# Mixes placed behind the joined maxima, one unit's rests subtracted on GpSimd, and a beginning with its loads and layout transfers in another order

**Trace summary.** How to read it: one execution, slowest core, us unless ns; L and a number is a source line. 1 busy time by engine, 2 the same in 40 slices (tenths; PEclk the granted TensorE clock), 3 DMA queues, 4 the chain that set the end, 5 groups by cost and what they waited for, 6 DMA issues and landing times.

```text
span 372.9 us, 6067 instructions; the slowest of 8 cores (366.6 to 372.9 us)
## 1 busy us (share of the span) xinstructions
PE 343.8 (92%) x1723; PEld 234.1 (63%) x1723; DVE 247.0 (66%) x543; ACT 166.0 (45%) x331; POOL 266.4 (71%) x352
## 2 busy tenths in 40 slices
PE   6888799989989999999999999999997999979994
PEld 2556478745656676757675767576854756665652
DVE  3869973388459836984698469846966666834642
ACT  1440622544255426542655264526454653518441
POOL 7646627768867987787779767976798567672770
PEclk9999989989999999999999999999999999989999
DMA  6884387001950294029501950194039400000002
GB/s 145 253 219 125 92 180 190 2 0 31 228 139 0 66 215 92 0 51 218 127 4 29 229 110 0 21 223 99 0 104 224 99 0 2 1 0 2 0 28 85
DMA packets 18672, 33.89 MB, mean 91 GB/s; under 512 B 4048, under 2 KB 11216, under 8 KB 18640
## 3 DMA queue, kind: packets, MB, share of 16 engines
q1 hardware_dynamic: 17632, 32.28, 37.2%
q10 hardware_dynamic: 1008, 1.23, 1.3%
HBM read 7.22 MB, written 1.05 MB: 22 GB/s over the span
## 4 chain that ended last, share of the span: by engine, by line
PE 69%; DVE 8%; DMA 7%; SPq 5%; issue 4%; POOL 3%; ACT 2%; ACTq 1%; DVEq 0%
PE y_ps L652 15%; PE g_ps L618 9%; PE st_ps L638 8%; PE st_ps L639 7%; PE g_ps L587 7%; PE g_ps L684 6%; DMA k<-parts 5%; PE g_ps L599 4%; PE g_ps L659 4%; DMA out_acc<-x 2%; PE g_ps L694 2%; SPq L525 2%; DVE parts L967 2%; PE g_ps L702 2%; PE g_ps L710 2%
## 5 line engine op out<-in xcount | busy, mean ns | idle before, releaser
L1131 POOL TENSOR_TENSOR acc_sb<-acc_sb,p_sb 128x512 f32<-128x512 f32 (+3 forms) x154 | 153.0, 1025 | 28.9 <-PE y_ps L652 28.9
L853 ACT ACTIVATE p_sb<-st_ps 128x512 f32<-128x512 f32 (+3 forms) x160 | 73.7, 468 | 106.6 <-PE st_ps L639 93.5
L638 PE MATMUL st_ps<-q,k 128*128 128x512 f32 (+1 forms) x192 | 75.7, 395 | 1.3 <-ACT p_sb L853 1.0
L618 PE MATMUL g_ps<-k,q 128*128 128x384 f32 (+3 forms) x192 | 63.1, 374 | 7.3 <-DMA k<-parts 3.2
L1008 DVE CUSTOM_DVE_ANT_0 masked<-g_ps,mask_b 128x256 bf16<-128x256 f32 (+3 forms) x128 | 61.0, 499 | 9.7 <-PE g_ps L618 8.9
L639 PE MATMUL st_ps<-q,k 65*128 65x512 f32 (+1 forms) x192 | 67.5, 352 | 0.0
L1012 DVE TENSOR_REDUCE far_low<-g_ps 128x1 f32<-128x384 f32 (+1 forms) x64 | 41.7, 651 | 24.2 <-PE g_ps L618 24.2
L652 PE MATMUL y_ps<-p_sb,v 128*64 128x512 f32 (+3 forms) x320 | 56.6, 472 | 0.0
L618 PEld LDWEIGHTS g_ps<-k,q 128*128 128x128 f32 (+1 forms) x192 | 35.8, 192 | 30.1 <-issue 15.8
L1118 POOL TENSOR_SCALAR_AFFINE_SELECT p_sb<-p_sb 128x128 f32<-128x128 f32 x112 | 35.1, 329 | 21.4 <-ACT p_sb L853 20.9
L994 DVE TENSOR_TENSOR out_acc<-g_ps,out_acc 128x512 f32<-128x512 f32 x32 | 22.0, 686 | 37.2 <-PE g_ps L684 37.2
(11 more groups left out here) (112 smaller groups left out, 514.4 us busy)
## 6 DMA issues: line engine op xcount, KB each, us to landing
k<-parts SPq DMA_DIRECT2D x84, 128.0 KB, 3.9
q<-parts SPq DMA_DIRECT2D x28, 256.0 KB, 4.1
q<-parts SPq DMA_DIRECT2D x32, 128.0 KB, 3.7
w_raw<-wqk SPq DMA_DIRECT2D x7, 256.0 KB, 4.3
out_acc<-x SPq DMA_DIRECT2D x4, 256.0 KB, 5.8
wv_raw<-wv SPq DMA_DIRECT2D x4, 256.0 KB, 5.4
wo_sb<-wo SPq DMA_DIRECT2D x1, 1024.0 KB, 6.4
k<-parts SPq DMA_DIRECT2D x16, 64.0 KB, 2.5
```

Of the source, the lines that this page charges most:

```text
L618: done(e, mm(g[:, 0:width], q_sb[s][0:rows, 0, h, P * t:P * t + P], k1[s][0:rows, h, lo:lo + width], start=True, stop=True))
L638: mm(st, k1[s][:, h, P * j:P * j + P], q_sb[s][:, 0, h, q], start=True, stop=False)
L853: A(probs(e.n), st_ps[e.n % 2][:, c0:HALF], ACT.Exp, scale=SCALE).then_inc(S["exp_done"], 1)
L1131: tt(a, a, probs(e.n), ALU.add).then_inc(S["acc_done"], 1)
```

**Old kernel.**

| | before |
|---|---|
| time, median of 3 runs | 375.53 us |
| the profiled execution: its time, and the span of its slowest core | 374.62 us, 372.9 us |
| spans of the 8 cores | 366.6 to 372.9 us |
| TensorE (PE) matmuls busy | 343.8 us, 92% |
| VectorE (DVE) busy | 247.0 us, 66% |
| ScalarE (ACT) busy | 166.0 us, 45% |
| GpSimd (POOL) busy | 266.4 us, 71% |
| PE busy from 0 to 80 us | 67.8 us |
| PE busy from 100 to 260 us | 156.3 us |
| PE busy from 300 to 373 us | 63.4 us |

**Reference program.**

```python
x = L0_attn_x                                  # 8 x 1024 x 256, f32, one batch row for each core
xn = _layernorm(x)                             # mean and variance over 256, eps 1e-5
# attention, H = 16 heads of 64
proj = xn @ W_in.T + b_in                      # W_in 3072 x 256: q, k, v
q, k, v = heads of proj                        # each 16 x 1024 x 64
q, k = rope(q), rope(k)                        # rotation by the position, halves of 32
att = softmax(causal(q @ k.T / 8))             # each head 1024 x 1024
y = (att @ v) joined over heads                # 1024 x 1024
attn = y @ W_out.T + b_out                     # W_out 256 x 1024
# mixing network
x_prev = xn shifted by one row, row 0 zero
xr = mu_r * xn + (1 - mu_r) * x_prev
xk = mu_k * xn + (1 - mu_k) * x_prev
ffn = sigmoid(xr @ W_r) * (square(relu(xk @ W_k)) @ W_v)
return x + attn + ffn
```

**Modification.**

- `slot`: the joined far maxima (`far_row`) go from place 2a to 2b in slot 1 and to 2c in slots 6 and 7; the output projection of quarter 0 of the unit before goes behind the value products; the events of the mixing network get other steps and places (the mixes `ffx` from one step behind to two and three), and its last quarter begins a step earlier.
- `beginning`: one value projection stands before the first maxima, the near maxima are cut in two groups of four with the rests `lo(1, 0)` between them, and the nine `warm` matmuls behind the first 22 are gone.
- The rests of unit 1 (`lo`) go from VectorE to GpSimd, those of unit 2's weights (`wlo`) go from VectorE to GpSimd too; the fourth layer norm tile of each half goes from GpSimd to VectorE, and each tile has a signal of its own.
- The output weights `wo` (1 MB) and `bo` are loaded behind the far layout DMAs; the second far layout of both heads is issued by ScalarE's queue on a semaphore of its own.
- `ending`: the output projection of quarter 0, out of slot 7, stands behind the last sum, and all stores behind it.

```diff
             at[s, "b"] += maxima(u, len(CHUNKS) - LATE + s * LATE // 2, LATE // 2)
-        at[2, "a"] += far_row(u)
+        at[2, "b" if u == 1 else "c" if u >= NP - 2 else "a"] += far_row(u)
         if nxt < NP:
             at[2, "a"] += [("operands", dict(u=nxt, part=1)), ("operands_rest", dict(u=nxt))]
-        at[1, "a"] += out_project(0, prev)
-        at[1, "b"] += visit(prev, 9, 10, 11) + visit(u, 0) + acc(prev, 9, 10, 11) + acc(u, 1)
+        at[1, "b"] += visit(prev, 9, 10, 11) + visit(u, 0) + acc(prev, 9, 10, 11) + acc(u, 1) + out_project(0, prev)
         at[3, "b"] += row_sums(1, prev)
...
         at[3, "a"] += project(0, 1, after) + turn(0, after)
-        at[(6, "c") if u else (7, "a")] += split(0, after)[:2]
+        at[6, "c"] += split(0, after)[:2]
         at[7, "b"] += project(1, 0, after)
...
     if u == 0:
-        at[1, "c"] += split(1, 1)[:1]
+        at[0, "c"] += [("wvlo", dict(u=2))]
+        at[1, "c"] += split(0, 1)[1:] + split(1, 1)[:1]
         at[2, "c"] += split(1, 1)[1:]
...
             at[s, "a"] += ffn(f, "xsum")
-    for f, first in enumerate((0, 6, 12, 17)):
-        for kind, part, behind, place in (("ffs", 1, 0, "b"), ("ffs", 0, 0, "c"), ("ffx", 1, 1, "a"), ("ffx", 0, 1, "c"), ("ffk", 0, 2, "b"),
-                                          ("ffr", 0, 3, "a"), ("ffe", 0, 4, "a"), ("ffd", 0, 4, "c"), ("ffg", 0, 5, "b"), ("ffv", 0, 6, "a")):
+    for f, first in enumerate((0, 6, 12, 16)):
+        for kind, part, behind, place in (("ffs", 1, 0, "c"), ("ffs", 0, 1, "c"), ("ffx", 1, 2, "c"), ("ffx", 0, 3, "a"), ("ffk", 0, 3, "b"),
+                                          ("ffr", 0, 4, "a"), ("ffe", 0, 5, "b"), ("ffl", 0, 6, "a"), ("ffd", 0, 6, "a"), ("ffg", 0, 6, "c"), ("ffv", 0, 7, "b")):
             s = first + behind - STEPS * (u - NP + 2)
...
                 at[s, place] += [(kind, dict(f=f, part=part))]
-    if u == NP - 1:
-        at[10, "c"] += out_project(0, u) + [("store", dict(k=0))]
     ev = []
...
     ev += project(1, 0, 0) + project(1, 1, 0) + turn(1, 0) + project(0, 0, 1) + project(0, 1, 1)
-    ev += turn(0, 1)[:1] + hi(1, 0) + turn(0, 1)[1:] + [("far_rounded", {})]
-    ev += [("warm", dict(k=4))] + maxima(0, 0, 8) + lo(1, 0) + project(1, 0, 1) + [("mt", dict(far=0, u=0))] + [("far_rest", {}), ("far_operands", {})]
+    ev += turn(0, 1)[:1] + hi(1, 0) + turn(0, 1)[1:] + values(2, 0) + [("far_rounded", {})] + maxima(0, 0, 4) + lo(1, 0) + maxima(0, 4, 4)
+    ev += project(1, 0, 1) + [("mt", dict(far=0, u=0)), ("far_rest", {}), ("far_operands", {})]
     ev += project(1, 1, 1) + [("whi", dict(u=2))] + turn(1, 1) + [("wlo", dict(u=2))]
-    ev += values(2, 0) + values(3, 0) + split(0, 1) + [("wvhi", dict(u=2)), ("wvlo", dict(u=2)), ("warm", dict(k=5))]
+    ev += values(3, 0) + split(0, 1)[:1] + [("wvhi", dict(u=2))]
     return ev
...
     u = NP - 1
-    return visit(u, 9, 10, 11) + [("last_sum", {})] + out_project(1, u) + [("store", dict(k=1))] + [("last_norm", dict(q=q)) for q in range(2)] + \
-        [e for k in (2, 3) for e in out_project(k, u) + [("store", dict(k=k))]]
+    norms = [[("last_norm", dict(q=q))] for q in range(2)]
+    return visit(u, 9, 10, 11) + [("last_sum", {})] + out_project(0, u) + norms[0] + out_project(1, u) + norms[1] + \
+        [("store", dict(k=k)) for k in range(2)] + [e for k in (2, 3) for e in out_project(k, u) + [("store", dict(k=k))]]
 
...
         "hi": dict(hi_ready=1, hi_first=int(f.get("u") == 0 and f.get("half") == 0)),
-        "lo": dict(lo_ready=f.get("c", 0)),
+        "lo": {"lo_alone" if f.get("u") == 1 else "lo_ready": f.get("c", 0)},
         "operands": {"operands_second" if f.get("part") else "operands_first": 16 * Q_DMAS},
...
         "far_rounded": dict(far_first=16 * 6),
-        "far_rest": dict(far_first=16 * 4),
-        "far_operands": dict(far_second=16 * 10),
+        "far_rest": dict(far_first=16 * 2, far_rest=16 * 4),
+        "far_operands": dict(far_second=16 * 8),
         "vproj": dict(v_ready=1),
...
                 pe.wait_ge(consts, N_CONSTS)
-                pe.wait_ge(S["xn_ready"], e.half + 1)
-                pe.wait_ge(S["xn_last"], e.half + 1)
                 for k in range(4):
+                    pe.wait_ge(S["xn_ready"], 4 * e.half + k + 1)
                     ins = nc.tensor.transpose(g[:, P * k:P * k + P], xn[:, 4 * e.half + k, P * e.c:P * e.c + P], ident[:, :])
...
                 elif e.u == 0 and e.idx == len(NEAR):
-                    pe.wait_ge(S["far_first"], 16 * 10)
+                    pe.wait_ge(S["far_first"], 16 * 8)
                 elif e.u == 0 and e.idx == len(NEAR) + len(FAR) // 2:
-                    pe.wait_ge(S["far_second"], 16 * 10)
+                    pe.wait_ge(S["far_second"], 16 * 8)
                 elif e.idx in (0, 4):
...
                     act.dma_start(q_sb[0][at, 0, 0, HALF:T].bitcast(F32), parts[0:32, part, HALF:T].bitcast(F32)).then_inc(S["far_first"], 16)
-                lay_out_second(act.dma_start, 0, 0, slice(HALF, T), S["far_first"])
+                for h in range(2):
+                    lay_out_second(act.dma_start, 0, h, slice(HALF, T), S["far_rest"])
 
...
                 if e.u == 0 and half == 1:
-                    act.wait_ge(S["lo_ready"], 4)
+                    act.wait_ge(S["lo_alone"], 2)
                 if e.u == 0 and e.n == BO_TILE:
...
                 A(gate, gate, ACT.Exp).then_inc(S["sig_exp"], 1)
+
+            def do_ffl(e):
                 act.wait_ge(S["sig_exp"], e.f + 1)
...
                 dve.wait_ge(S["ln_rstd"], e.half + 1)
-                for t in tiles[:3]:
-                    ins = ts(xn[:, t, :], out_acc[:, t, :], mv[:, t, 0:1], rstd[:, t:t + 1], ALU.subtract, ALU.mult)
-                ins.then_inc(S["xn_ready"], 1)
+                for t in tiles:
+                    ts(xn[:, t, :], out_acc[:, t, :], mv[:, t, 0:1], rstd[:, t:t + 1], ALU.subtract, ALU.mult).then_inc(S["xn_ready"], 1)
 
...
                 dve.wait_ge(S["lo_ready"], e.before("lo_ready"))
+                if e.before("lo_alone"):
+                    dve.wait_ge(S["lo_alone"], e.before("lo_alone"))
                 if e.u == 0:
...
 
-            def do_ln(e):
-                t = 4 * e.half + 3
-                pool.wait_ge(S["ln_rstd"], e.half + 1)
-                nc.gpsimd.tensor_scalar(xn[:, t, :], out_acc[:, t, :], mv[:, t, 0:1], rstd[:, t:t + 1], ALU.subtract, ALU.mult)\
-                    .then_inc(S["xn_last"], 1)
+            def do_lo(e):
+                if e.u != 1:
+                    return
+                pool.wait_ge(S["hi_ready"], e.before("hi_ready"))
+                cols = slice(HALF * e.half, HALF * e.half + HALF)
+                ins = tt(parts[:, 2 + e.c, cols], turned_in(e)[:, 2 * e.c, :], parts[:, e.c, cols].bitcast(F32), ALU.subtract)
+                if e.c == 1:
+                    ins.then_inc(S["lo_alone"], 1)
 
             def do_wlo(e):
-                if e.u >= 2:
+                if e.u >= 3:
                     return
...
                     dma(dst, src).then_inc(small_in, 16)
-                for dst, src in ((wo_sb[:, :, :], wo.rearrange("(n p) d -> p n d", p=P)),
-                                 (bo_sb, bo.rearrange("(o d) -> o d", o=1).broadcast_to([P, D]))):
-                    dma(dst, src).then_inc(weights_in, 16)
 
...
                 lay_out_first(dma, 0, 1, far, S["far_second"])
-                lay_out_second(dma, 0, 1, far, S["far_second"])
+                for dst, src in ((wo_sb[:, :, :], wo.rearrange("(n p) d -> p n d", p=P)),
+                                 (bo_sb, bo.rearrange("(o d) -> o d", o=1).broadcast_to([P, D]))):
+                    dma(dst, src).then_inc(weights_in, 16)
 
...
                             lay_out_first(dma, 1, h, slice(0, T), S["operands_second" if h else "operands_first"], range(2))
-                        sp.wait_ge(S["lo_ready"], 4)
+                        sp.wait_ge(S["lo_alone"], 2)
                     lay_out_first(dma, 1, e.part, slice(0, T), S["operands_second" if e.part else "operands_first"], range(2, 4))
...
                     sp.wait_ge(S["hi_ready"], 2 * e.u + 2)
-                    sp.wait_ge(S["lo_ready"], 2 * e.u + 2)
+                    sp.wait_ge(S["lo_ready"], 2 * e.u)
                     if e.u >= 2:
```

More of the change, by code:

```diff
@@ L193, in slot @@
     if nxt < NP:
-        counts = (0, 0, 0, 0, 4, 3, 2, 2, 2, 3, 2, 2)
+        counts = (0, 0, 0, 0, 4, 1, 3, 3, 2, 3, 2, 2) if u == 1 else (0, 0, 0, 0, 4, 3, 2, 2, 2, 3, 2, 2)
         done = 0
@@ L310, in signals @@
         "stats": dict(ln_stats=f.get("q", 0) % 2),
-        "ln": dict(ln_aggr=1, ln_var=1, ln_log=1, ln_rstd=1, xn_ready=1, xn_last=1),
+        "ln": dict(ln_aggr=1, ln_var=1, ln_log=1, ln_rstd=1, xn_ready=4),
         "xb": dict(xb_ready=1),
@@ L323, in signals @@
         "ffr": dict(sig_split=2),
-        "ffe": dict(sig_exp=1, sig_ln=1),
+        "ffe": dict(sig_exp=1),
+        "ffl": dict(sig_ln=1),
         "ffd": dict(sig_diff=1),
@@ L497, in wait_operands @@
```

(17 more changed lines are left out.)

**Forecast.** The prediction took TensorE to bound the middle, with gains only where it stands still: 4.0 us in the beginning and the rest at the end, 8.0 us less 2.0 us of new waits, so 375.5 - 6.0 = 369.5 us, range 366.5 to 373.3 us.

**After the run.** Run time went up by 2.6%.

| | before | after |
|---|---|---|
| time, median of 4 runs each | 375.03 us (374.28 to 375.54) | 385.25 us (382.98 to 390.44) |
| ratio after to before, 95% interval | | 1.026 (1.017 to 1.035) |
| the profiled execution: its time, span of its slowest core | 374.62 us, 372.9 us | 382.98 us, 380.1 us |
| spans of the 8 cores | 366.6 to 372.9 us | 370.6 to 380.1 us |

The interval leaves out the run of 390.44 us, in which two cores of one die ran at a granted clock of 0.91; the median of the other three is 383.81 us. The forecast was 369.5 us.

What follows compares the result with a forecast made beforehand.

Steps and rivals of the forecast that it cites:

- Little that the change moves can be won in the middle.: From 100 to 260 us: TensorE is busy 156.3 of 160 us, so little can be won there; no gain counted.
- The beginning, 4.0 us to be won.: Beginning, TensorE busy 67.8 of 80 us: 1.0 us from layer norm, 0.5 from loads, 2.5 from rests and value projection.
- on VectorE the fourth layer norm tile should cost a few tenths: Beginning: GpSimd's 1.40 us tile stands in the chain of waits; moving it to VectorE was counted as 1.0 us won.
- The waits of 2.1 us and 1.4 us that were to go: Beginning: TensorE's waits for a far maximum and before a value projection; 2.5 us of these 3.5 counted as won.
- new waits: 2.0 us set against the gains: near maxima behind rests, mask and sum work queued on GpSimd, far maxima row arriving later.
- The 0.5 us for the output weights loaded late: Beginning: near operands take 5.24 us to land while bulk loads run; without output weights among them, 0.5 us won.
- The last slots and the end, 4.0 us to be won.: Last two slots and end: 3.5 us from joined far maxima waits, 0.5 us from the wait for last normalised values.
- TensorE's waits for the joined maxima: Last slots: two waits, 4.9 us in all, because mixes stand ahead on VectorE; moving the mixes behind counted as 3.5 us.
- the wait for the last normalised values: End: the moved output projection fills this 1.2 us wait; later stores give part back, so 0.5 us counted.
- The way to the other side.: GpSimd's rests delay masks and unit 1's layout; late far row holds score tiles, slots 1, 6, 7: 378 us; slower chance 0.06.

**Why the prediction was wrong.**

The forecast was 369.5 us, 6 us faster; the kernel came out at 385.25 us against 375.03 us, 2.6% slower.

**The main cause.** In the slots the change puts the output projection of quarter 0 behind the value products. VectorE adds that projection up just ahead of the instruction that joins the far maxima, so the join, an elementwise maximum of 128x8 numbers with two inputs in SBUF, comes 2.4 us or more into a run of eight sums on GpSimd. In 11 of 40 cases over the eight cores (slots 1 to 5) it then takes 2.66 to 4.14 us, where before it never took over 0.25 us. TensorE waits up to 3.06 us for it and, in the case read closely, then works for 5 us at a granted clock of 0.66; all in all a held join costs its core 2.1 to 4.9 us. Which slots are hit differs from core to core, and the time is that of the slowest core. That the join's meeting with GpSimd's run is the cause is shown from three sides: with this one line put back the kernel took 372.0 us; with this one line moved in the kernel before it took 387.1 us; and with the line left where the change put it, but the join made a reduction with one input, none of 64 joins took over 0.2 us and the kernel took 374.3 us. That it is the second input that counts, and not the kind of operation, no run shows by itself.

Where the changed kernel lost or won, by the median core: up to the first row sum of TensorE (step 9 of slot 0) it lost 2.1 us, from there to step 9 of slot 5 it lost 6.1 us (187.1 to 193.2), and behind that it won 3.2 us (101.2 to 98.0). The slowest core (span 380.1 us against 372.9 us) had more of the first two: 85.3 us up to the first row sum and 194.6 us in the middle.

**"Little that the change moves can be won in the middle."** This is the step that failed: the sum puts the middle slots at nothing, and they cost 6.1 us by the median core. It asked only what could be won there, TensorE being busy 156.3 of 160 us, and gave the moved projection no price at all. A stretch in which the limiting engine never waits is one in which each new wait counts in full. The wait it would bring could be seen in outline: the add of the projection and the join stand in a row on VectorE, and the transpose on TensorE waits for the join.

**The beginning, 4.0 us to be won.** Lost 2.1 us instead. The step "on VectorE the fourth layer norm tile should cost a few tenths", counted as 1.0 us won, was wrong in sign. A tile that meets nothing does take 0.41 us there, but those of the second half meet GpSimd's weight rests (the subtractions that leave the low part of the weights): four tiles took 3.29 us where three had taken 1.22 us, and everything behind them came later (the first near maximum 29.6 us after 27.0 us). With the fourth tile of each half put back on GpSimd, in a kernel that had the projection in its old place and the near maxima together again, the time fell from 370.5 to 366.4 us. The waits of 2.1 us and 1.4 us that were to go did go or shrink (to none, and to 0.6 us). But the low parts of queries and keys computed between the near maxima, allowed for among 2.0 us of "new waits", made TensorE wait 3.1 us and work at a granted clock of 0.50 to 0.67, by core, from 35 to 40 us; with the maxima together again the time fell by 1.6 us. The 0.5 us for the output weights loaded late bought nothing here, though the transfers did get shorter, as the forecast had it: those of the near layout landed 3.0 us after their issue (median of 64, 2.3 to 3.8 us) where they had taken 3.7 us (2.8 to 6.0 us), but they were issued later, and the first near maximum then started behind the moved value projection, 1.3 to 2.0 us after the last of them had landed.

**The last slots and the end, 4.0 us to be won.** Right in mechanism, and the total nearly so, but not term by term: TensorE's waits for the joined maxima there fell from 4.9 to 3.3 us, 1.6 us where 3.5 us were counted, the wait for the last normalised values from 1.2 to 0.3 us, where 0.5 us were counted, and the stretch by 3.2 us. With the projection put back these waits were 2.6 us and the stretch was 4.2 us shorter than before (101.2 to 97.0), so the projection also stood in the way of these joins.

**The way to the other side.** The forecast named 378 us, by way of GpSimd's rests delaying masks and of a far row placed late in slots 1, 6 and 7. A wait for a far row shows, 2.4 us on the slowest core, but in slot 0, where the row was not moved. Neither carries the loss: with both kept and only the projection put back the kernel was faster than before. The range, 366.5 to 373.3 us, would have held the kernel with the one line put back, 372.0 us.

**What a page says of it.** The Trainium skill, "SBUF — State Buffer", section "Who interferes with whom", says that a VectorE instruction with two SBUF inputs contends with a GpSimd instruction that reads SBUF, that a reduction never does on this chip, and that the ports they share are an exclusive lock, where the order of issue decides who blocks. The trace agrees with the first two: the elementwise join was held up to 4.14 us, the reduction took 0.16 us at the same place. On the third it shows more. Every join that met GpSimd's work in slots 1 to 5 ended 0.02 to 0.04 us behind the end of a GpSimd instruction, but not always of the first: in 11 of 40 it was held through three or five sums more and the masks behind them, where the eight sums took 6.1 us, about 0.8 us each.

What stays open is why one join at 2.45 us into the run passes in 0.22 us (core 6, 207.35 us) and another at 2.44 us is held for 3.89 us (core 3, 212.46 us). Before the change the join also met GpSimd's work in these slots and never waited beyond the instruction under way. What decides was not tested. The recorded overlap of two GpSimd instructions at the point in question does not tell them apart: 0.03 to 0.05 us for joins that got in, 0.04 to 0.06 us for joins that were held.

**What to carry to other kernels.**

Before moving an instruction of one engine, look at what its reader on the next engine stands in front of: here a projection on TensorE moved an add on VectorE, and that add moved an instruction of 8 columns into another engine's run. Small instructions with two SBUF inputs on VectorE, when TensorE waits for them, should either come before GpSimd's long run of tensor work or be written as a reduction with one input, which was never held here; a held instruction can take as long as what is left of the run. One tensor input alone is not enough: the layer norm tile, one tensor and two scalars per partition, was held too. And where the spans of cores with the same program spread from 370.6 to 380.1 us, compare the longest duration of each line between cores and not its mean: the median of the join's line on the slowest core was 0.39 us, its longest 2.67 us.

**What the runs showed of the hardware.**

- An elementwise maximum of 128x8 on VectorE took 0.16 us when free. Beside GpSimd's back-to-back work it ended just behind the end of one of GpSimd's instructions: of the one under way (0.17 to 0.25 us), of the next (0.51 to 0.54 us), or only of the last of the run (2.66 to 4.14 us).
- Whether it was held came out differently on cores with the same program and offsets into the run that agree within 0.01 us. The middle stretch then took 187.6 to 195.6 us, by core, and 187.4 to 187.6 us with the one line put back.
- A layer norm tile of 128x256 with one tensor input and two scalars per partition took about 0.41 us on VectorE when free (three in 1.22 us); four beside two weight rests on GpSimd took 3.29 us, the longest of them 1.37 us.
- After TensorE's waits of 1.8 and 3.1 us (one core each, up to 174.1 and 35.4 us) the granted clock was 0.66 from 175 to 180 us and 0.50 from 35 to 40 us.
